# Layer 1 on a core's own tokens: head projection in parts, cross-attention normalised on its output, second norm taken from the first's variance

**Profiler page.** The page is one execution under the profiler, slowest core; times in us unless marked ns, Lnnn a source line. Parts: engine busy times, 40 slices in busy tenths (PEclk is TensorE's granted clock), DMA queues, the critical chain, the costliest instruction groups (busy, mean ns, idle before and its releaser), DMA issues.

```text
span 479.2 us, 7032 instructions; the slowest of 8 cores (469.6 to 479.2 us)
## 1 busy us (share of the span) xinstructions
PE 397.8 (83%) x2728; PEld 283.9 (59%) x2728; DVE 299.3 (62%) x613; ACT 208.3 (43%) x431; POOL 116.1 (24%) x129
## 2 busy tenths in 40 slices
PE   1899989689899798879979696896999457379994
PEld 1568786456666588722447596685444336267883
DVE  5699978577767278777486799885023565331403
ACT  2476422656766000475119440498988024112200
POOL 3550100368665431000020042361000131110000
PEclk9999999899999799865589799896999987786887
DMA  7750070000000000000200000000000099200000
GB/s 209 221 165 0 0 220 1 1 2 2 1 8 1 1 1 2 26 1 0 67 5 19 0 1 0 0 2 2 1 1 1 24 206 328 74 1 0 0 2 22
DMA packets 17963, 19.42 MB, mean 41 GB/s; under 512 B 6402, under 2 KB 15277, under 8 KB 17930
## 3 DMA queue, kind: packets, MB, share of 16 engines
q1 hardware_dynamic: 16042, 16.34, 11.9%
q10 hardware_dynamic: 1888, 2.63, 1.8%
HBM read 18.71 MB, written 0.26 MB: 40 GB/s over the span
## 4 chain that ended last, share of the span: by engine, by line
PE 51%; DVE 17%; issue 15%; ACT 7%; POOL 6%; DMA 4%; SPq 0%; POOLq 0%; DVEq 0%; ACTq 0%
PE PS L419 24%; PE PS L881 4%; PE PS L869 4%; PE PS L750 3%; PE PS L627 3%; POOL R L1171 2%; ACT R L1363 2%; DMA R<-in_xT_dram 2%; DVE R L1782 2%; PE PS L611 2%; PE PS L735 2%; DVE st L1513 2%; DVE nm L1668 2%; DMA R<-in_fside_dram 1%; PE PS L589 1%
## 5 line engine op out<-in xcount | busy, mean ns | idle before, releaser
L1127 POOL TENSOR_TENSOR rstd<-ve,nhalf 128x2 f32<-128x2 f32 x21 | 15.5, 740 | 166.5 <-DVE ve L1520 166.5
L1363 ACT ACTIVATE R<-PS,nm 128x256 f32<-128x256 f32 x80 | 36.9, 476 | 27.4 <-DVE nm L1668 24.4
L419 PE MATMUL PS<-R 128*128 128x256 f32 (+1 forms) x168 | 43.2, 420 | 3.6 <-issue 2.9
L1171 POOL TENSOR_TENSOR R<-R,rs 128x1024 f32<-128x1024 f32 x20 | 37.6, 1893 | 34.5 <-DVE rs L1675 34.5
L419 PEld LDWEIGHTS PS<-R 128*128 128x128 f32 x168 | 34.4, 206 | 11.1 <-issue 5.0
L1685 DVE COPY R<-PS 128x512 f32<-128x512 f32 x40 | 27.4, 687 | 13.2 <-PE PS L611 12.9
L1668 DVE TENSOR_REDUCE nm<-PS 128x4 f32<-128x1024 f32 x20 | 24.4, 1225 | 17.0 <-PE PS L589 9.7
L1459 ACT ACTIVATE R<-PS 128x1024 f32<-128x1024 f32 x32 | 32.6, 1024 | 4.6 <-PE PS L869 2.6
L611 PE MATMUL PS<-ident,R 128*128 128x128 f32 x160 | 27.4, 297 | 5.3 <-POOL R L1171 5.3
L419 PE MATMUL PS<-XOT,R 128*128 128x256 f32 x96 | 28.0, 464 | 2.3 <-issue 1.2
L627 PE MATMUL PS<-R 128*64 128x128 f32 x320 | 27.7, 296 | 2.3 <-DVE R L1685 2.2
(11 more groups left out here) (267 smaller groups left out, 853.9 us busy)
## 6 DMA issues: line engine op xcount, KB each, us to landing
R<-in_K_rwkv_dram SPq DMA_DIRECT2D x2, 1024.0 KB, 12.5
R<-in_V_rwkv_dram SPq DMA_DIRECT2D x2, 1024.0 KB, 13.2
R<-in_wqkv_l_dram SPq DMA_DIRECT2D x3, 512.0 KB, 12.7
R<-in_fside_dram SPq DMA_DIRECT2D x2, 616.0 KB, 8.2
X<-in_x_dram SPq DMA_DIRECT2D x4, 256.0 KB, 5.4
R<-in_xT_dram SPq DMA_DIRECT2D x1, 1024.0 KB, 10.2
R<-in_w_fcT_dram SPq DMA_DIRECT2D x1, 1024.0 KB, 8.9
R<-in_w_projT_dram SPq DMA_DIRECT2D x1, 1024.0 KB, 11.7
```

Of the source, the lines that this page charges most:

```text
L419: ins = mm(dst, lhsT, rhs, start=(first and i == 0), stop=(last and i == len(pairs) - 1))
L1171: pool.tensor_tensor(E[:, i % 2, h:h + 4], E[:, i % 2, h:h + 4], rs[:, i % 2, h:h + 4].unsqueeze(2).to_broadcast([P, 4, KEYS]), ALU.mult). ...
L1363: ins = act.activation(E[:, i % 2, x], s[:, e, j], ACT.Exp, bias=nm[:, i % 2, x:x + 1], accum_out=sm[:, i % 2, x:x + 1])
```

**Starting point.**

| before | value |
|---|---|
| device time, median of 2 runs | 483.55 us (483.23 to 483.88) |
| profiled execution, its own time | 481.07 us |
| its span, slowest core (all cores) | 479.2 us (469.6 to 479.2) |
| busy: PE, DVE, ACT, POOL | 397.8, 299.3, 208.3, 116.1 us |
| DMA read from HBM | 18.71 MB |
| self-attention's last output products end | 369.26 us |
| head projection's products | 372.89 to 379.35 us |
| own tokens turned, first cross scores | 384.83 us |
| `fside` tiles land | about 386.6 and 390.8 us |
| last cross weights turned | 403.1 us |
| cross output projection's products end | 407.57 us |
| turned second norm, first product with `Wr` | 416.26 us |
| gate applied; product with `Wo` ends | 422.33; about 425.3 us |
| products of the experts, routing and gated expert | 432.02 to 472.9 us, 41.4 us busy |
| last operation ends | 476.7 us |

**Task.**

```python
x = _layernorm(x + _L1_attn_ref(...))          # ends: softmax(q k) v per head, then @ proj_w.T + proj_b
x = _layernorm(x + _L1_xattn_ref(x, ctx, ctx, fside))
x = _layernorm(x + _L1_ffn_ref(x, ...))

def _L1_xattn_ref(queries, keys, values, bias, w_out):   # 16 heads of 16, 77 keys, no q/k/v weights
    logits = einsum('bhqd,bhkd->bhqk', q, k) + bias      # bias: (1, 16, 1024, 77)
    weights = softmax(logits * (1.0 / sqrt(hd)), axis=-1)
    attn = einsum('bhqk,bhkd->bhqd', weights, v)
    return combined(attn) @ w_out

def _L1_ffn_ref(x, ...):
    xln = _ln(x, ln1_w, ln1_b)                           # a second norm, right after _layernorm; eps 1e-5 in both
    att_out = sigmoid(xln @ Wr) * (xln @ Wv) @ Wo
    rwkv_state = xln @ Ws
    x = x + att_out
    h = _ln(x, ln2_w, ln2_b)
    ...                                                  # two experts with 1024 hidden units, a gated one, routing
```

**Change tried.**

- The head projection is made in three calls, of group 0, groups 1 and 2, and group 3, into two banks of PSUM of its own; group 0's comes ahead of the spreading product of the last group.
- SyncE issues `w_out` and the bias once the last self-attention scores are done, the seven weights and the experts' first matrices once the last output products are, and the experts' second ones after the projection.
- Cross-attention's keys in blocks and padded values are laid out by GpSimd during self-attention, in other buffers; VectorE did it after the last group.
- The exp values are turned without being divided. VectorE copies the reciprocals 16 times wide, TensorE turns them, ScalarE copies them, and VectorE multiplies the values' output by them as it leaves PSUM.
- The second norm's reciprocal deviation comes from the first's variance: with v the variance and e = 1e-5, it is (v (1 + e) + e e)^-0.5, and both norms are applied to the same input, the second first.
- The first half of the product with `Ws` stays ahead of that with `Wo`, the second half goes behind it.

The diff, cut (hunks without a line of work, and the semaphores' names, are left out):

```diff
         OS = r(28672, NO)
         RC = r(29184, NO)
         r1 = r(29696, 512)
-        qrest = r(30208, 512)
         junkf = r(30720, 2, D)
         wqkv1 = r(31232, DC, 3 * D)
         projp = r(32768, 4, D)
 
-        kblk1 = r(0, DC, 8, S2)
-        vpad1 = r(1232, H, 32, parts=S2)
+        kblk1 = r(10656, DC, 8, S2)
+        vpad1 = r(30208, H, 32, parts=S2)
         w_out = r(1744, DC, D)
         biasb = r(8192, TO, H, S2)
         SC = r(2256, TO, H, S2)
         PTx = r(11888, 2, H, P, parts=S2)
         oT1 = r(28672, DC, NO)
+        RT = r(29184, TO, DC, P)
+        RX = r(30720, TO, H, DK)
         XP = r(29696, TO, D)
...
         R1 = ring("den_bank", [bk[7]])
+        PJ = ring("proj_bank", [PS[:, 4:6, 0:D]])
...
+            def project_groups(lo, hi):
+
+                pe.wait_ge(ot_ready, hi)
+                for j in range(TO):
+                    ins = accumulate(g.bank(PJ)[:, j], [(OTp[:, i, P * j:P * j + P], projp[:, i]) for i in range(lo, hi)],
+                                     first=(lo == 0), last=(hi == HG))
+                if hi == HG:
+                    ins.then_inc(PJ.full, 1)
+
...
+            project_groups(0, 1)
             spread(HG - 1)
+            project_groups(1, HG - 1)
+            project_groups(HG - 1, HG)
             pe.wait_ge(S1.free, g.total(S1))
-            pe.wait_ge(ot_ready, HG)
-            if g.claim(V):
-                pe.wait_ge(V.free, g.space(V))
-            s = g.bank(V)
-            for j in range(TO):
-                ins = accumulate(s[:, D * j:D * j + D], [(OTp[:, k, P * j:P * j + P], projp[:, k]) for k in range(4)])
-            ins.then_inc(V.full, 1)
-            mark("self", V)
             pe.wait_ge(xn_ready, 4 * U + 1)
             turn_own(XO)
 
 
             pe.wait_ge(A.free, g.total(A))
-            pe.wait_ge(kv1_ready, 1)
+            pe.wait_ge(PJ.free, g.total(PJ))
...
             def cross_scores(t):
                 for m in range(DC):
@@ -925,9 +935,9 @@
                         mm(s[:, 0:4 * S2], xo(m, t), kblk1[:, m, 4 * hh:4 * hh + 4].rearrange("p h k -> p (h k)"),
                            start=True, stop=True).then_inc(V.full, 1)
 
-            def cross_probs(t):
-                for i in range(4):
-                    pe.wait_ge(en_ready, 2 * t + i // 2 + 1)
+            def cross_probs(t, half):
+                pe.wait_ge(sc_exp, 2 * t + half + 1)
+                for i in (2 * half, 2 * half + 1):
                     if g.claim(A):
                         pe.wait_ge(A.free, g.space(A))
                     s = g.bank(A)
...
             def cross_values(t):
-                pe.wait_ge(A.free, g.total(A, marks["cp"][t]))
                 if g.claim(V):
                     pe.wait_ge(V.free, g.space(V))
                 s = g.bank(V)
                 for h in range(H):
+                    if h % 8 == 0:
+                        pe.wait_ge(A.free, g.total(A, marks["cp"][2 * t + h // 8]))
                     m, j = h // 8, 32 * ((h % 8) // 2)
                     ins = mm(s[j:j + 32, P * m:P * m + P], vpad1[:, h], PTx[:, t, h], start=(h % 2 == 0), stop=(h % 2 == 1))
                 ins.then_inc(V.full, 1)
+                mark("ov", V)
+
+            def turn_sums(t):
+                pe.wait_ge(den_ready, 2 * t + 2)
...
+                    pe.wait_ge(A.free, g.space(A))
+                s = g.bank(A)
+                for c in range(DC):
+                    ins = pe.transpose(s[:, P * c:P * c + P], RX[:, t, 8 * c:8 * c + 8].rearrange("p h d -> p (h d)"), ident[:])
+                ins.then_inc(A.full, 1)
+                mark("rt1", A)
 
             cross_scores(0)
             cross_scores(1)
-            cross_probs(0)
-            cross_probs(1)
+            cross_probs(0, 0)
+            cross_probs(0, 1)
+            cross_probs(1, 0)
             cross_values(0)
+            turn_sums(0)
+            cross_probs(1, 1)
             cross_values(1)
+            turn_sums(1)
             pe.wait_ge(ld_wout, 16)
-            pe.wait_ge(V.free, g.total(V))
             if g.claim(V):
                 pe.wait_ge(V.free, g.space(V))
             s = g.bank(V)
             for j in range(TO):
+                pe.wait_ge(V.free, g.total(V, marks["ov"][j]))
                 ins = accumulate(s[:, D * j:D * j + D], [(oT1[:, c, P * j:P * j + P], w_out[:, c]) for c in range(DC)])
             ins.then_inc(V.full, 1)
             mark("cross", V)
...
 
-            pe.wait_ge(xn_ready, 4 * U + 3)
+            pe.wait_ge(xn_ready, 4 * U + 2)
...
             wide(V, Wv, own)
-            wide(A, Ws, own)
-            mark("st", A)
+            if g.claim(A):
+                pe.wait_ge(A.free, g.space(A))
+            state = g.bank(A)
+            accumulate(state[:, 0:NO], [(w7[:, Ws, c, 0:P], own(c)) for c in range(DC)])
             pe.wait_ge(V.free, g.total(V))
             if g.claim(V):
                 pe.wait_ge(V.free, g.space(V))
@@ -993,6 +1021,8 @@
             for j in range(TO):
                 ins = accumulate(s[:, D * j:D * j + D], [(G[:, c, P * j:P * j + P], w7[:, Wo, c]) for c in range(DC)])
             ins.then_inc(V.full, 1)
+            accumulate(state[:, NO:2 * NO], [(w7[:, Ws, c, P:2 * P], own(c)) for c in range(DC)]).then_inc(A.full, 1)
+            mark("st", A)
             pe.wait_ge(A.free, g.total(A, marks["st"][0]))
             wide(A, W2, lambda c: ST[:, c])
             mark("ss2", A)
@@ -1082,14 +1112,17 @@
                 sp.dma_start(projp[32 * (h % HG):32 * (h % HG) + DK, h // HG], a["projT"][DK * h:DK * h + DK, :]).then_inc(ld_w1, 16)
             sp.dma_start(projp[DK:DK + 1, 0], a["proj_b"]).then_inc(ld_w1, 16)
 
-            sp.wait_ge(V.full, g.total(V, marks["self"][0]))
+            sp.wait_ge(S1.full, HG * T)
             sp.dma_start(w_out, a["w_out"].rearrange("(c p) n -> p c n", p=P)).then_inc(ld_wout, 16)
             for t in range(TO):
                 sp.dma_start(biasb[:, t], a["fside"][:, P * t:P * t + P, :].rearrange("h q k -> q h k")).then_inc(ld_bias[t], 16)
+            sp.wait_ge(O1.full, HG)
...
             for x in range(2):
                 sp.dma_start(Krw[:, x], a["K_rwkv"][x].rearrange("(c p) n -> p c n", p=P)).then_inc(ld_exp, 16)
+            sp.wait_ge(PJ.full, 1)
+            for x in range(2):
                 sp.dma_start(Vrw[:, x], a["V_rwkv"][x].rearrange("(c p) n -> p c n", p=P)).then_inc(ld_exp, 16)
...
-            def rstd_unit(u=None):
+            def rstd_unit(u=None, n=2):
 
                 k = norm[0]
                 norm[0] += 1
                 u = k % U if u is None else u
                 pool.wait_ge(ve_ready, (k + 1))
-                pool.tensor_tensor(rstd[:, 2 * u:2 * u + 2], ve[:, 2 * u:2 * u + 2], nhalf[:, 0:2], ALU.pow).then_inc(rstd_ready, 1)
+                pool.tensor_tensor(rstd[:, 2 * u:2 * u + n], ve[:, 2 * u:2 * u + n], nhalf[:, 0:n], ALU.pow).then_inc(rstd_ready, 1)
 
...
-            pool.wait_ge(R1.full, HG)
+            pool.wait_ge(A.full, g.total(A, marks["split"][0]))
             pool.memset(vpad1, 0.0).then_inc(vpad1_zero, 1)
+            pool.wait_ge(vpad1_zero, 1)
+            for e in range(2):
+                pool.tensor_copy(vpad1.rearrange("p (i e) c -> p i e c", e=2)[:, :, e, DK * e:DK * e + DK],
+                                 ctxV[:].rearrange("p (i e d) -> p i e d", e=2, d=DK)[:, :, e]).then_inc(kv1_ready, 1)
+            for m in range(DC):
+                pool.tensor_tensor(kblk1[:, m], ctxT[:, m].unsqueeze(1).to_broadcast([P, 8, S2]),
+                                   headm[:].unsqueeze(2).to_broadcast([P, 8, S2]), ALU.mult).then_inc(kv1_ready, 1)
             rstd_unit(0)
             for k in range(2 * TO):
                 t, half = k // 2, slice(8 * (k % 2), 8 * (k % 2) + 8)
                 pool.wait_ge(mx_ready, k + 1)
                 pool.tensor_tensor(SC[:, t, half], SC[:, t, half], mx[:, t, half].unsqueeze(2).to_broadcast([P, 8, S2]), ALU.subtract).then_inc(sc_shift, 1)
-            rstd_unit(0)
-            rstd_unit(0)
+            rstd_unit(0, 4)
             rstd_unit(0)
             pool.tensor_tensor(XO[:], XO[:], XP, ALU.add).then_inc(x2_ready, 1)
             rstd_unit(0)
-            assert norm[0] == 4 * U + 5, norm[0]
+            assert norm[0] == 4 * U + 4, norm[0]
...
-            for k in range(2 * TO):
+            def cross_exp(k):
                 t, half = k // 2, slice(8 * (k % 2), 8 * (k % 2) + 8)
                 act.wait_ge(sc_shift, k + 1)
                 act.activation(SC[:, t, half], SC[:, t, half], ACT.Exp, scale=DK ** -0.5).then_inc(sc_exp, 1)
-            for t in range(TO):
-                for i in range(4):
+
+            def cross_evac(k):
+                for i in (2 * (k % 2), 2 * (k % 2) + 1):
                     act.wait_ge(A.full, g.take(A))
                     s = g.bank(A)
-                    act.activation(PTx[:, t, 4 * i:4 * i + 4], s[0:S2].rearrange("p (h q) -> p h q", h=4),
```

(92 more changed lines are left out.)

**Predicted.** It took one dependent chain from layer 1's self-attention to the experts as the bound, VectorE bounding cross-attention; 9.1 + 2.7 + 0.8 = 12.6 us took 483.55 to 471.0 us, range 467 to 477.

**Outcome.** The edit saved 2.6% of the run time.

The changed kernel took 469.69 us (median, 465.72 to 474.69) beside 483.20 us before (477.00 to 502.34): ratio 0.9739, 95% interval 0.9692 to 0.9785, faster. Medians are of all executions; ratios compare only those in the chip's faster state, so the two can differ by some tenths of a percent. The profiled execution took 471.69 us by its own time; its slowest core is core 2 with a span of 469.9 us (before: 481.07 and 479.2 us).

A forecast was written before the change was run, and what follows sets the result against it.

The forecast's parts named there:

- Head projection: Behind self-attention's last head group: made in parts, three quarters beside sums and reciprocal, saves 3.5 of 4.9 us; parts may overhang.
- Bias load: Before cross-attention's scores: landed after 10.45 us of pure wait; issued near the last exp, it lands before the scores need it.
- Cross-attention with the load: Through the output projection: VectorE bounds it, turnings skip the division; end 398.5 instead of 407.6, 9.1 us including projection's 3.5.
- Second norm: Layer 1's second norm: its own statistics and power go, 2.8 us, less a wider small operation, 2.7 us gained.
- Half of the product with `Ws` behind that with `Wo`: Ahead of `Wo`: half of the `Ws` product leaves the path, counted as 0.8 us.
- GpSimd's layout of cross-attention's keys and values: During self-attention: GpSimd's preparation of keys and values is hidden or inside the output projection's end at 398.5.
- Clock after denser work: Experts: loss not sized; at worst 0.61 instead of 0.81 adds 13.5 us, about 484.5 us; chance of slower 0.02.

The follow-up runs named there:

- the four single steps: Changed kernel with one alteration each: layout moved later (ratio 0.9746), loads issued after the whole projection (0.9846), weights divided before turning (0.9925), head projection whole (0.9878).

**Why the prediction held, and where its steps missed.**

The main cause of the outcome is the shorter chain between self-attention's last exp and the second norm of layer 1's own tokens: 43.90 us in the mean of the cores before, 32.86 us after. Two parts carry it. The head projection, made in parts beside the last group's normalisation, took the stretch behind the last exp from 9.80 to 5.66 us; with the projection whole again, alone, it took 10.56 us, and the kernel 472.65 us beside 478.94 of the kernel before on that chip (ratio 0.9878, the changed kernel's on another 0.9802). Dividing on the output instead of on the weights took the stretch from the first bias addition to the output projection from 20.72 to 16.49 us; with the division put back alone it took 20.90 us, and the kernel 474.56 us on that same chip (0.9925). The changed kernel itself was not run on that chip, so that the price of each part is read from its stretch, and the times only show that each counts. The second norm without statistics of its own gave 2.44 us by the timelines; no run put it back alone.

Point by point, with the forecast of 12.6 us (471.0 us; measured 469.69, a ratio of 0.9739, that is 12.6 us, and on another chip 9.6 us):

- Head projection, forecast 3.5 us: 4.14 us in the mean. On the five cores where the old projection ran mostly at the lower clock, one of which the forecast was read from, it was 5.2 us (10.8 to 5.66 us for the stretch), on the other three 2.4 (8.1 to 5.66). There the term was under-sized: in parts the projection runs at full clock, and the middle parts didn't overhang, as they ended (378.77) with the reciprocal (378.84).
- Bias load, told as landing after 10.45 us of pure wait: this reading missed. With the loads issued after the projection again, alone, a DMA row of 7.50 us stood in the chain, and the way from the head projection to the end of the output projection grew by 0.24 us in the mean (23.25 to 23.49). Statistics, norm, turning and scores filled the time of the load. A chain of waits names what came last and not by how much. The sum didn't fall with it, since it counted the whole stretch step by step and not this row.
- Cross-attention with the load, forecast 5.6 us (9.1 less the projection's 3.5): 4.46 us (0.23 and 4.23). Over-sized. With the projection's 4.14 the stage gave 8.6 us in the mean of the cores, beside 9.1 forecast. From the last self-attention product to the output projection's end the slowest core took 28.0 us (before 38.3), beside 29.2 forecast. So the split between the two terms was off more than the stage.
- Second norm, forecast 2.7 us: 2.44, because the power four wide takes 1.01 us and not 0.70.
- Half of the product with `Ws` behind that with `Wo`, forecast 0.8 us: 0.21 in the mean. On the slowest cores the way from the first product with `Wr` to the addition went from 9.04 to 8.30 us, as forecast; on cores 0, 4, 6 and 7 the first 20 records took 7.2 to 7.5 us instead of 6.24, mostly at the lower clock.
- GpSimd's layout of cross-attention's keys and values, forecast as hidden: this step failed. It held up a VectorE subtraction on the critical path by 2.56 us (2.98 instead of 0.42), on every core. Moved behind the last head split, alone, it is hidden: 9.2 instead of 11.76 us to the first score. On one chip the ratio to the kernel before was then 0.9755 instead of 0.9802, a difference that lies just within the uncertainty.
- Clock after denser work, left open, with experts at 0.61 of full speed as what was feared: no such loss. They ran at 1.00 or 0.81 but for stretches of a few us at 0.50, and took 3.0 us less. About half of this is the 0.81 level, on four cores before and two after; it fell otherwise on other chips (on all 8 cores of one, on none of another), and I don't credit it to the change. The other half is the half-clock stretch at the experts' start, about 7 us on all 8 cores before and about 3 us or none after: on cores clear of 0.81 the experts took 36.0 to 37.7 us instead of 38.3 to 38.5. It was at most about 3 us in each of the six later profiles of the changed kernel and its variants too, on two chips; but there is only one profile of the kernel before, and no run shows the cause.

So the forecast total is met by terms that offset one another: 11.0 us in the four stretches of the chain and 0.5 behind them, 3.0 us of clock in the experts, which no term of the forecast held, less 3.6 us of collision and longer self-attention and 1.7 us ahead of it: 9.2 us in the mean of the cores of the two profiled executions, 9.3 between their slowest spans. The 12.6 us are those of the ratio over many executions, and another chip gave 9.6. That forecast and measurement agree to a few tenths is therefore partly luck.

**What to carry to other kernels.**

A load's row in the chain of waits is not its price: look at what the engines did beside it. At most the gap between its landing and the moment at which the rest was ready counts, and less if a later step would have waited anyway: of the row of 7.50 us, 0.4 us reached the first addition of the bias in the mean of the cores and 0.2 us the end of the stage. Work moved to an idle GpSimd isn't hidden by GpSimd's idleness; look at what VectorE does with two SBUF inputs at that moment, and place it where VectorE waits, and then look at the clock behind it, since part of the gain can be lost there (here about 1.7 us at the experts' start). Divide by a sum after the product where the output is smaller than the weights: the turnings then wait for the exp alone, and the last sum has only a short tail.

**What was unexpected of the hardware.**

- The subtraction on VectorE (two inputs in SBUF) ended only after both of GpSimd's products were through: 327.01 against 326.72 us, and so, 0.3 us after the second, on all 40 cores of the five profiled executions with the early layout. The trace gives its start and its end, not whether it stood still between them. In the Trainium skill, the page "SBUF — State Buffer", section "Who interferes with whom", says that a VectorE instruction with two SBUF inputs contends with a GpSimd instruction that reads SBUF. The trace agrees: 2.98 us beside GpSimd's products, which read SBUF, and 0.42 us without.
- The longer idle time showed in self-attention's clock in two ways. Ahead of the last turns TensorE idled 0.65 to 1.16 us before the change and 3.2 to 3.72 us after. On the cores with 3.2 to 3.6 us, a single stretch at half clock of about 14 us began there, and self-attention took 38.7 to 38.9 us. With 3.72 us it was 7 us, on some cores followed by another 10 us (37.66 or 41.9 us of self-attention). Before, and with the layout moved, it was 10 us on every core and 38.3 to 38.7 us.
- A third level, 0.81, came behind cross-attention: for about 50 us from 418 us on, on cores 2 and 3 of the changed kernel's first profile; for 46 to 47 us in two parts on cores 2, 3, 6 and 7 before; for 7 to 15 us on all 8 cores of the chip on which the changed kernel was run again; on no core of the chip on which the four single steps were tried. Stretches of the changed kernel's first profile, on core 0 and then on core 2:

```profile
440.00:455.00 15.00, 15.00 (x75) 13.32 (x74) 4.54 (x22) 0.81 (x2) 0.00 (x0) 1.00 0.00 1
```

```profile
440.00:455.00 15.00, 15.00 (x62) 12.87 (x62) 4.84 (x22) 0.90 (x3) 0.00 (x0) 0.81 0.00 1
```

Core 0 finished 75 records and core 2 only 62 of the same products; over all 72 records of the experts' last part it was 15.70 against 19.08 us. In the Trainium skill, the page "TensorE: Matmul & The Clock Gate", section "Seeing it yourself", tells of a peak-current limit that takes a whole die to 13/16 of the clock once three of its cores run dense products. The level agrees (0.81); here it was two cores of a die (2 and 3) while 0 and 1 of the same die stayed at 1.00, and in this the measurement decides.
